# Grouped-query attention: the group's weights rounded and subtracted in three and two pieces

## The diff under test

VectorE rounds a group's 3072 projection columns in three pieces of 1024 (key and value weights first) in steps 11, 13 and 15, in place of all in step 13, and the 2048 output columns in two pieces in steps 5 and 6 (for the first group in units 0 and 1), in place of all in step 5 (unit 0). GpSimd subtracts piece by piece. TensorE waits for the first piece before keys and values, for all three before queries, and for one half of the output weights before each two heads of the output product. The semaphores count pieces.

```diff
@@ -320,6 +320,8 @@
     slopes = gqa_slopes(GROUPS * G)
     VALS = 3
     AHEAD = 2
+    PIECES = 3
+    PIECE = early.tensors[0].shape[-1] // PIECES
     with ExitStack() as ctx:
         def sb(name, shape, dt=FP32):
             return ctx.enter_context(nc.sbuf_tensor(f"gqa_{name}", shape, dt))
@@ -361,30 +363,46 @@
+        def qkv_split(g):
+
+            return 1 + PIECES * g
+
+        def qkv_piece(i):
+
+            at = (i - 1) % PIECES
+            return slice(at * PIECE, (at + 1) * PIECE)
+
+        def out_piece(i):
+            return slice(i * WO // 2, (i + 1) * WO // 2)
+
         @block.sync
         def _(sp):
             for g in range(GROUPS):
                 if g + 1 < GROUPS:
-                    sp.wait_ge(S["w_lo"], g + 1)
+                    sp.wait_ge(S["w_lo"], qkv_split(g))
                     if g:
-                        sp.wait_ge(S["wo_lo"], g)
+                        sp.wait_ge(S["wo_lo"], 2 * g)
                     sp.dma_start(stage[:], d["Wqkv0"][g + 1]).then_inc(S["w"], 16)
-                    sp.wait_ge(S["w_lo"], g + 2)
+                    sp.wait_ge(S["w_lo"], qkv_split(g + 1))
                 else:
-                    sp.wait_ge(S["wo_lo"], g)
+                    sp.wait_ge(S["wo_lo"], 2 * g)
                 sp.dma_start(stage[:, 0:WO], d["Wo0"][g]).then_inc(S["w"], 16)
 
         @block.gpsimd
         def _(pool):
             def qkv_low(g):
-                pool.wait_ge(S["w_hi"], g + 1)
-                nc.gpsimd.tensor_tensor(w_lo[:], stage[:], w_hi[:].bitcast(FP32), ALU.subtract).then_inc(
-                    S["w_lo"], 1)
+                for i in range(PIECES):
+                    cols = qkv_piece(i)
+                    pool.wait_ge(S["w_hi"], qkv_split(g - 1) + i + 1)
+                    nc.gpsimd.tensor_tensor(w_lo[:, cols], stage[:, cols], w_hi[:, cols].bitcast(FP32),
+                                            ALU.subtract).then_inc(S["w_lo"], 1)
 
             def out_low(g):
-                pool.wait_ge(S["wo_hi"], g + 1)
-                nc.gpsimd.tensor_tensor(wo_lo[:], stage[:, 0:WO], wo_hi[:].bitcast(FP32),
-                                        ALU.subtract).then_inc(S["wo_lo"], 1)
+                for i in range(2):
+                    cols = out_piece(i)
+                    pool.wait_ge(S["wo_hi"], 2 * g + i + 1)
+                    nc.gpsimd.tensor_tensor(wo_lo[:, cols], stage[:, cols], wo_hi[:, cols].bitcast(FP32),
+                                            ALU.subtract).then_inc(S["wo_lo"], 1)
 
             def biases(g):
                 for h in range(G):
@@ -429,7 +447,8 @@
         ALL = GROUPS * UNITS
 
         Q, SSQ, KTR, TAIL = NT // 2, NT // 2 + 2, NT // 2 + G * NH2, NT // 2 + G * NH2 + 3
-        SPLIT_OUT, SPLIT_QKV = AHEAD + 3, TAIL - 2
+        SPLIT_OUT = (AHEAD + 3, AHEAD + 4)
+        SPLIT_QKV = (Q + 7, KTR + 1, TAIL)
 
         def output_of(v):
 
@@ -461,7 +480,7 @@
 
                 if step < Q:
                     if step == 0:
-                        pe.wait_ge(S["w_lo"], g + 1)
+                        pe.wait_ge(S["w_lo"], qkv_split(g - 1) + 1 if g else 1)
                     for t in (2 * step, 2 * step + 1):
                         tok = slice(t * P, (t + 1) * P)
                         wait_projection_bank(pe, g, t)
@@ -474,6 +493,8 @@
                     i = step - Q
                     h, half = divmod(i, NH2)
                     tok = slice(half * HALF, (half + 1) * HALF)
+                    if i == 0:
+                        pe.wait_ge(S["w_lo"], qkv_split(g))
                     wait_projection_bank(pe, g, NT + i)
                     for c in range(KC):
                         ins = split_matmul(nc, bank[i % 2][:], (query_weights(w_hi, c, h),
@@ -544,14 +565,14 @@
 
             def output(g, b, t):
 
-                if b == 0 and t == 0:
-                    pe.wait_ge(S["wo_lo"], g + 1)
                 nb = BATCHES * g + b
                 if t == 0:
                     pe.wait_ge(S["o_copied"], G * (nb + 1))
                 if 2 * nb + t >= 1:
                     pe.wait_ge(S["y_added"], 2 * nb + t)
                 for h in range(G):
+                    if b == 0 and t == 0 and h % 2 == 0:
+                        pe.wait_ge(S["wo_lo"], 2 * g + h // 2 + 1)
                     tok, cols = slice(t * P, (t + 1) * P), slice(h * C, (h + 1) * C)
                     ins = split_matmul(nc, bank[7][:], (o_hi[:, nb % 2, h, tok], o_lo[:, nb % 2, h, tok]),
                                        (wo_hi[:, cols], wo_lo[:, cols]), h == 0, h == G - 1)
@@ -675,18 +696,23 @@
             dve.wait_ge(S["kw0"], 2)
             nc.vector.tensor_tensor(kw[:], nw[:, 0:1], nw[:, 1:2], ALU.mult).then_inc(S["kw"], 1)
 
-            def split_qkv(g):
-                dve.wait_ge(S["w"], 16 * max(2 * g, 1))
-                if g:
+            def split_qkv(g, i):
+
+                if i == 0:
+                    dve.wait_ge(S["w"], 16 * 2 * g)
+                    dve.wait_ge(S["kv_mm"], NT * g)
+                if i == 1:
                     dve.wait_ge(S["q_mm"], G * NH2 * g)
-                    dve.wait_ge(S["kv_mm"], NT * g)
-                nc.vector.tensor_copy(w_hi[:], stage[:]).then_inc(S["w_hi"], 1)
-
-            def split_out(g):
-                dve.wait_ge(S["w"], 16 * min(2 * g + 3, 2 * GROUPS))
-                if g:
-                    dve.wait_ge(S["y_mm"], NT * g)
-                nc.vector.tensor_copy(wo_hi[:], stage[:, 0:WO]).then_inc(S["wo_hi"], 1)
+                cols = qkv_piece(i)
+                nc.vector.tensor_copy(w_hi[:, cols], stage[:, cols]).then_inc(S["w_hi"], 1)
+
+            def split_out(g, i):
+                if i == 0:
+                    dve.wait_ge(S["w"], 16 * min(2 * g + 3, 2 * GROUPS))
+                    if g:
+                        dve.wait_ge(S["y_mm"], NT * g)
+                cols = out_piece(i)
+                nc.vector.tensor_copy(wo_hi[:, cols], stage[:, cols]).then_inc(S["wo_hi"], 1)
 
             def project(g, step):
                 b = g % 2
@@ -704,8 +730,8 @@
                     if n >= 2:
                         dve.wait_ge(S["ssq"], n - 1)
                     nc.vector.tensor_copy(q_sq_hi[:, n % 2, :], q_sq[:]).then_inc(S["sq_hi"], 1)
-                if step == SPLIT_QKV and g + 1 < GROUPS:
-                    split_qkv(g + 1)
+                if step in SPLIT_QKV and g + 1 < GROUPS:
+                    split_qkv(g + 1, SPLIT_QKV.index(step))
                 if step == TAIL:
                     dve.wait_ge(S["root"], 2 * g + 2)
                     nc.vector.reciprocal(qinv[:, b, :], qinv[:, b, :]).then_inc(S["inv"], 1)
@@ -771,8 +797,8 @@
                 if u < ALL:
                     g = u // UNITS
                     bias_and_max(u)
-                    if u == 0 or (g and u % UNITS == SPLIT_OUT):
-                        split_out(g)
+                    if u < 2 if g == 0 else u % UNITS in SPLIT_OUT:
+                        split_out(g, u if g == 0 else SPLIT_OUT.index(u % UNITS))
                     if g + 1 < GROUPS:
                         project(g + 1, u % UNITS)
                 if 0 <= u - AHEAD - 1 < ALL:
```

## The program it belongs to

```python
B, S, DM = (1, 256, 512)          # x is drawn with 4 batches
H, HKV, HD = (32, 8, 128)
q = (x @ Wq.T).reshape(b, s, H, HD).transpose(0, 2, 1, 3)
k = (x @ Wk.T).reshape(b, s, HKV, HD).transpose(0, 2, 1, 3)
v = (x @ Wv.T).reshape(b, s, HKV, HD).transpose(0, 2, 1, 3)
q = _rmsnorm(q, q_norm_w)
k = _rmsnorm(k, k_norm_w)
qg = q.reshape(b, HKV, G, s, HD)
scores = jnp.einsum('bkgqd,bksd->bkgqs', qg, k) / math.sqrt(HD)
bias = jnp.where(rel > 0, NEG_INF, slopes[:, :, None, None] * rel)
attn = jax.nn.softmax(scores + bias[None], axis=-1)
out = jnp.einsum('bkgqs,bksd->bkgqd', attn, v)
return out.transpose(...).reshape(b, s, H * HD) @ Wo.T
```

## Baseline

| | |
|---|---|
| time, median of 3 runs | 2423.61 us (2420.09 to 2424.41) |
| profiled execution, its own time | 2419.34 us |
| its span | 2417.4 us |
| busy PE / DVE / ACT / POOL | 1993.9 / 1411.4 / 1147.7 / 820.0 us |
| PE busy, 100 to 400 us of the span (inside this layer) | 287.39 us of 300 |
| PE busy, 400 to 720 us (inside this layer) | 306.13 us of 320 |

### One profiled run, no edit

The page is one execution under the profiler, slowest core; times in us unless marked ns, Lnnn a source line. Parts: engine busy times, 40 slices in busy tenths (PEclk is TensorE's granted clock), DMA queues, the critical chain, the costliest instruction groups (busy, mean ns, idle before and its releaser), DMA issues. The chain is left out here.

```text
span 2417.4 us, 36568 instructions
## 1 busy us (share of the span) xinstructions
PE 1993.9 (82%) x12491; PEld 1504.1 (62%) x12491; DVE 1411.4 (58%) x3331; ACT 1147.7 (47%) x3024; POOL 820.0 (34%) x692
## 2 busy tenths in 40 slices
PE   6899999999998697777754587867689999978993
PEld 5688878878876586322224465536478878756772
DVE  3344444444445424999986664544488998974135
ACT  3555655655655523755545400133066666652221
POOL 4533343343320221666640100010255555544202
PEclk9899999999999898899886688876899999998996
DMA  2100100010000400000000410003300000014375
GB/s 92 44 18 27 35 28 27 21 42 27 18 18 1 165 16 6 1 0 1 0 8 0 147 60 3 3 24 157 123 1 1 1 1 1 1 33 187 129 251 173
DMA packets 37980, 114.47 MB, mean 47 GB/s; under 512 B 5619, under 2 KB 6643, under 8 KB 33443
## 3 DMA queue, kind: packets, MB, share of 16 engines
q1 hardware_dynamic: 35236, 103.74, 12.4%
q0 software_dynamic: 2560, 8.39, 1.1%
HBM read 89.57 MB, written 22.54 MB: 46 GB/s over the span
## 5 line engine op out<-in xcount | busy, mean ns | idle before, releaser
L745 DVE TENSOR_TENSOR gqa_out_t_lo<-bank,gqa_out_t_hi 128x256 fp32r<-128x256 f32 x128 | 54.3, 425 | 306.4 <-ACT gqa_out_t_hi L647 306.4
L1118 PE MATMUL bank<-ssm_read_out,ident 128*128 128x512 f32 x256 | 152.4, 686 | 67.4 <-POOL ssm_read_out L1216 56.7
L1216 POOL TENSOR_TENSOR ssm_read_out<-ssm_state,ssm_c_row 128x512 f32<-128x512 f32 x128 | 167.2, 1306 | 94.7 <-DVE ssm_state L1317 92.3
L633 ACT ACTIVATE gqa_scores<-gqa_scores,gqa_denominators 128x128 f32<-128x128 f32 (+1 forms) x256 | 102.6, 448 | 145.8 <-DVE gqa_denominators L737 145.8
L263 PE MATMUL bank<-ident,branch 128*128 128x128 f32 x256 | 57.0, 411 | 126.7 <-ACT branch L238 126.5
L1317 DVE TENSOR_TENSOR_SCAN ssm_state<-ssm_decay,bank 128x512 f32<-128x512 f32 x128 | 155.3, 1214 | 2.3 <-ACT ssm_decay L1200 1.6
L404 POOL TENSOR_TENSOR gqa_q_sq<-gqa_q_t 128x512 f32<-128x512 f32 x64 | 66.6, 1041 | 249.3 <-ACT gqa_q_t L602 246.5
L2326 POOL TENSOR_TENSOR mla_queries_t<-mla_queries_t,mla_rotated 64x256 f32<-64x256 f32 x128 | 92.6, 723 | 165.8 <-DVE mla_rotated L2371 165.8
L263 PEld LDWEIGHTS bank<-ident,branch 128*128 128x128 f32 x256 | 50.2, 219 | 133.9 <-ACT branch L238 122.8
L1118 PEld LDWEIGHTS bank<-ssm_read_out,ident 128*128 128x128 f32 x256 | 43.8, 205 | 142.6 <-POOL ssm_read_out L1216 119.0
L2240 PE MATMUL bank<-mla_w_value_out,mla_out_t 128*128 128x512 f32 x256 | 130.7, 594 | 0.0
(11 more groups left out here) (422 smaller groups left out, 6384.7 us busy)
## 6 DMA issues: line engine op xcount, KB each, us to landing
gqa_weights<-in_Wqkv SPq DMA_DIRECT2D x8, 1536.0 KB, 6.7
gqa_weights<-in_Wo SPq DMA_DIRECT2D x8, 1024.0 KB, 4.9
moe_experts<-in_w SPq DMA_DIRECT2D x16, 512.0 KB, 10.9
moe_by_slot<-mix_zero SPq DMA_DIRECT2D x31, 256.0 KB, 8.3
moe_tile_rows<-moe_by_slot SPq DMA_DIRECT2D x31, 256.0 KB, 3.7
moe_tile_down<-in_down SPq DMA_DIRECT2D x31, 256.0 KB, 3.2
moe_results<-moe_tile_out SPq DMA_DIRECT2D x31, 256.0 KB, 3.4
mla_w_out<-in_w_out SPq DMA_DIRECT2D x4, 1024.0 KB, 6.5
```

Of the source, the lines that this page charges most:

```text
L633: ins = nc.scalar.activation(p, p, ACT.Copy, scale=den[:, u % 3, i:i + 1])
L1118: nc.tensor.matmul(bank[Y + i][:], ident[:], hc[:, u % READS, :], start=(n == 0), stop=(n == STATES - 1)).then_inc(S["y_mm"], 1)
L1216: nc.gpsimd.tensor_tensor(hc[:, u % READS, :], hs[:, u % SCANS, :], c_row[:, (u // 2) % CS, :], ALU.mult).then_inc(S["read"], 1)
```

## On the chip

| | before | changed |
|---|---|---|
| time, median of 6 runs each | 2421.11 us (2415.71 to 2424.41) | 2443.3 us (2441.65 to 2447.8) |
| profiled execution, its own time and its span | 2419.34, 2417.4 us | 2447.8, 2445.9 us |
| busy PE / POOL | 1993.9 / 820.0 us | 2006.3 / 826.3 us |

The account below looks back on a forecast made before the run. TensorE was taken to set the pace during a group's sixteen steps. Six added waits of 1.85 us less the 2.8 us gain made 8.3 us slower: 2432 us predicted, range 2424 to 2436.

Parts of the forecast that it names:

- Where the change would hurt: Groups 1 to 6: in-order GpSimd must subtract the later-cast second output-weight half before squaring the next query, so TensorE waits longer.
- the rival's way to a time near the one before: VectorE's second cast comes early enough, or TensorE catches up in a group's light last steps: 2420 us; chance within 0.2%: 0.18.
- The length of the wait: TensorE's wait for GpSimd's query squares, 0.44 us before, was to grow by about 1.85 us in groups 1 to 6.
- The price of the wait: Each of groups 1 to 6 was to lose just the added wait, 1.85 us, counted as 6 x 1.85.
- The gain of 2.8 us at the start: Ahead of the first projection inside the loop, TensorE's 2.77 us wait for the weights' low half was to vanish.
- The later thirds of the projection weights' cast: They were to fall into gaps of VectorE and cost nothing.

## Review

### Why the prediction was right in direction and wrong in size

The forecast was 8.3 us more, and 22.2 us were measured. The main cause is one wait and what it does to TensorE's clock, six times over. With the second half of the output weights cast one unit later, GpSimd, which works in order, stood idle for 2.36 us ahead of the second half's subtraction and squared the next query late; TensorE waited 2.43 us for those squares in place of 0.44 us and then ran its next products at a granted clock of 0.72 (mean of 6 us) in place of 1.00. Each of the six groups became 3.59 us longer. With only the place of one square in GpSimd's order altered, all else of the change kept, the kernel took 2418.36 us, 0.9996 times the time before (0.9985 to 1.0008).

- **Where the change would hurt** was forecast rightly: GpSimd's in-order queue held up by VectorE's later cast, in groups 1 to 6, with TensorE the engine that loses. The trace shows the wait in each of the six, 2.43 us long. TensorE did not make it up in the light last steps of a group, which was the rival's way to a time near the one before.
- **The length of the wait** was nearly right: 1.85 us more was forecast, 1.99 us measured. The halves were a little longer than half of the whole: the cast 0.68 us against 0.61, the subtraction 2.39 us against 2.30.
- **The price of the wait is the step that failed.** The prediction put it at the wait's own length, and so the slower clock behind it at nothing. Measured, each group grew from 91.87 to 95.46 us, by 3.59 us: 1.99 us of waiting, and 1.61 us in which the products behind the gap (5.83 us in place of 4.22) ran slowly. After the gap a product of 512 columns held the next one back for 0.42 us (308.01 to 308.43 us), at full clock for 0.23 us (301.19 to 301.42 us); the granted clock was 0.51 there and 1.00 before, TensorE's two levels, 1.2 and 2.4 GHz. The Trainium skill's page "TensorE: Matmul & The Clock Gate", section "Wait — 56ns, not 53.3ns?", has 426.7 ns and 215.7 ns from one such product to the next at the two levels; the trace agrees with the first, and at full clock the products stand a little further apart here. With eight unused products put into the gap of each group the clock stayed at 1.00 and the kernel took 2434.83 us, 8.5 us less than the changed one, though TensorE began the sum of squares as late as in the changed one; each group became 1.59 us shorter by it. So of the 21.5 us that six groups lost, about 9.7 us (6 x 1.61) are the clock.
- **The gain of 2.8 us at the start** did not come. TensorE began the first projection inside the loop without its wait, and then stood 3.26 us for ScalarE's copies of the values. ScalarE was held by VectorE, which waited for the transfer of the output weights until 83.62 us, as it did before (83.61 us): that transfer still goes out only when all three pieces are subtracted (issued at 78.79 us, before at 78.89 us). The wait that ended first was removed, and the next one, which ends when it did before, took its place. Behind it TensorE's granted clock was 0.50 (86 to 90 us). The end of group 0 came 1.1 us later than before in the profiled execution. With the unused products, which change nothing in group 0, it came 0.2 us earlier, so single executions of the same start differ by more than 1 us. With both halves of the output weights cast together it came 0.3 us earlier, with the thirds cast together 1.4 us later, and with the square moved forward, which also removes a wait of 1.40 us in group 0, 2.5 us earlier.
- **The later thirds of the projection weights' cast** were held to be free, and in the places where the change put them they are: the kernel that squares earlier keeps them and is as fast as the one before. Cast one behind the other in step 13, while GpSimd already subtracts the first, they took 4.03 us in place of 1.75 us for the whole, and the kernel took 2457.12 us.

In the two profiled executions the terms add up to more than the 22.2 us between the medians. The end of group 0 came 1.1 us later, groups 1 to 6 took 21.5 us more, and the last group, which projects nothing and which the forecast left out, 4.6 us more: 27.3 us at the layer's last output product, of the 28.5 us by which the spans differ. The profiled execution of the changed kernel is the slowest of its six. In its last group TensorE's waits were those of before, but the granted clock was 0.94 in place of 1.00; in the four kernels made from the changed one it was 0.96 to 0.98 there, and that group took 1.3 to 3.0 us more than before. One execution of each kernel was profiled, so whether the change causes this or executions differ is not shown.

Open too is a difference of a few microseconds outside this layer. From the first stores of zeros to the expert slots until the first latent attention scores, all in layers that no edit touches, single executions took between 383 and 389 us (384.4 before, 384.2 after, 389.4 with the square moved forward); the mean granted clock there was 0.80 in all three. That is as large as the 4.7 us by which the kernel with the moved square ends this layer earlier than the kernel before (788.19 against 792.92 us), while its median is only 1.0 us lower.

### What to carry to other kernels

When a piece of work is cut in two and the second half is put later, look at what stands behind it in the queue of every engine that must take it up: an in-order engine will hold all that follows. Moving the independent work between the halves cured it here (2418.36 us), and gave the time of the kernel before; a gain from the cut does not show in it. A wait on TensorE may cost more than its length: look at the granted clock and at the spacing of the products behind it, and compare the time from the wait to a fixed later product. Before a wait is counted as a gain, find the next wait behind it, above all one that ends with a transfer.

### What was not expected of the hardware

- A gap of 2.43 us in an otherwise busy stretch was followed by products at half speed in each of the six groups of the changed kernel, but not always. In the kernel that casts its thirds together the same wait, also 2.43 us long, left the clock at full in four of the six groups. Its busy times behind the wait in two of them (stretch, length, busy time of PE, PEld, DVE, ACT and POOL, granted clock, DMA share, GB/s) show both cases:

```profile
506.00:512.50 6.50, 6.14 (x31) 5.09 (x32) 4.59 (x15) 3.12 (x10) 3.68 (x4) 1.00 0.45 187
603.50:610.00 6.50, 6.14 (x26) 4.92 (x26) 3.22 (x10) 2.31 (x8) 3.67 (x4) 0.75 0.45 188
```

  Gaps of 1.26 and 1.40 us, in group 0 before and after, left the granted clock at 1.00. In the last group of the changed kernel it fell to half three times behind single waits of at most 1.31 us, where the kernel before, with the same waits, kept 1.00 throughout. So the length of the gap alone does not tell the two cases apart; what does stays open.
- Useless products can make a kernel faster: 48 of them, 12 us of TensorE's time, saved 8.5 us, since they filled time in which it waited and the clock stayed at full behind them.
- A cast of 128x1024 on VectorE took 0.68 us alone and 2.83 us beside a subtraction on GpSimd that had started before it.
